# Softmax row minima of negated scores in one VectorE operation, two small operands moved to PSUM, and new issue orders in a four-layer graph network kernel

## The chip, the cores and the metric

The kernel runs on one core of a Trainium2 chip. The metric is the device time of one execution in microseconds; the time before is the median of three runs.

## The reference

For each of 16 batches of 512 nodes with 256 features, four layers follow one another, each on `relu(layernorm(x))` and each added to `x`. Cut to what matters:

```python
h = relu(layernorm(x)); x = x + hypergraph_conv_layer(h, adj)        # stage F of the kernel
h = relu(layernorm(x)); x = x + attention(h, nodemask, adj)          # end of F, and A
h = relu(layernorm(x)); x = x + pairwise_softmax_mix(h, adj)         # stage B
h = relu(layernorm(x)); x = x + graph_sage(h, adj)                   # stage B

# attention, 8 heads of 64:
dots = einsum('bhid,bhjd->bhij', q, k) * 64 ** -0.5
attn = softmax(where(mask, dots, -big)) * 0.33 + 0.33 * adj + 0.33 * exp(-adj)
# pairwise_softmax_mix: A = exp(leaky(8 * tanh((s_i + s_j) / 8))) * adj
out = (A / A.sum(-1)) * adj.sum(-1) @ x @ w
# graph_sage:
relu(concat(x, adj @ x / max(adj.sum(-1), 1e-6)) @ W.T)
```

## The kernel before

The work of a batch is cut into three stages, F, A and B, and these run as a pipeline over batches: a part holds stage F of one batch, A of the batch before it and B of the one before that. There are 18 parts; the first has F alone, the second F and A, the one before last A and B, the last B alone, and 14 have all three. Each engine takes its tasks in a fixed order: a letter string per engine (`ORDER`) says from which stream the next task is taken (S score, M max, I bias, E exp, H and L/W the two f16 pieces of a row tile, T its transpose, P the product with V, B the main tasks of stage B, F those of stage F). Products of all stages share four PSUM banks in rotation, so a product waits until the use four before it has been read out; scores have three banks of their own. For a row tile of scores, VectorE adds the mask and takes the row maximum, a second small operation scales and negates it, and ScalarE takes the exponential with that as bias.

Of the kernel before, what the change touches and what calls it, by code (L numbers as in the profile page):

```python
# [15 lines left out]
P = 128  # L16
# [41 lines left out]
def tiles(name, count, behind=None):  # L58

    tasks = []  # L60
    for t in range(count):
        tasks.append((name, t))
        if behind and t:
            tasks.append((behind, t - 1))
    return tasks + ([(behind, count - 1)] if behind else [])
# [19 lines left out]
    "Z": ("A", tiles("zv", NT)),  # L85
    "S": ("A", tiles("score", PAIR_TILES)),
    "M": ("A", tiles("max", 2 * PAIR_TILES)),
    "I": ("A", tiles("bias", PAIR_TILES)),
    "E": ("A", tiles("exp", 2 * PAIR_TILES)),
    "H": ("A", tiles("high", PAIR_TILES)),  # L90
    "L": ("A", [("low", k) for k in range(0, PAIR_TILES, 2)]),
# [16 lines left out]

ORDER = {
    "FA": {  # L110
        "sp": ("XBXTTJTTTTTTTTTTTTTTOOOJJJO"),
        "pool": ("GBKWWFWFWWBFWWWFOOBBBOOBKFKK"),
        "act": ("BJQBGFEEVHEQEBFHEEBZHQVEEQHEEVBFHVBEEBJFBBQHFQEZEZEEFFEFFHHBBZFBFBEHEBEHFFEEFFHFEFFF"
                "FEHFEEFHEFEFBEEHHFBFFFEEHJFOFFOBFFOOJBB"),
        "dve": ("FBMKMBBIMQBMIMMLVIMQMFIMMVQBBBILQMMVIFMVMLMQBMIBFMBBBBBQIKMFNBFIFKBFFFFFLBMFMIFMMFLI"
                "FFBFFFBFBFBFBBBMMBMBNLIMIMMMBIFBMKBFIFLFMMINFBFFFLBBBFFFFFFBFFFBBBNFFFFB"),
        "pe": ("BQBBBSBFFSVSQJKZSVBBSBQQBVFSVFSQSPPFQSPZZPFFBFFZSFFPSBBBFFFPFBBPSJKJPSSPBPFFBFFBSPBF"
                "BFFBFSBPKKFFFFPFFJFFPPPBFFBFBF"),
    },
    "FAB": {  # L120
        "sp": ("JJJJXTXTTTTTTTTTTTTTTTOOBOO"),
        "pool": ("KWKKKGFWFBWWBBWBBFWBWWFOOFOO"),
        "act": ("VVVEEQHEEVQJHQJJEEHEEJFEFGEFHHFFEQEZHQFEEQHFFFBZZZFBBEEHFEEBBBBHBFBEEBHEFBFFBEHEEFHF"
                "FFFEEHEEHFFBFFBEFEBHFFEFEBHBBBFOFOFOFFO"),
        "dve": ("VMMVIMMIVQMMLVIQMMQMKIBMKFIKLFBFBMBMBKBFBLIMBMQBFIMQMFQFFFFFFNLIMMFIBMBMFBMBBBIMLIMF"
                "BBBMBFFFFFIFFFMNMBLBBBBIBMMIBBBMLMFFMMFIFIBNFBFFLFFFFFFFFFFNBFBBFBBBBBFF"),
        "pe": ("VVSVSQSVQJSQJBSJKKJKSFFBPFFBKBFQPSZQQSFPPFSFFZZZFBBSFPSBBBBBSFPPSFFFPBBBPSBFPFFFSPFF"
                "FSFBPFBFPFFBBFFFFBBPPBPFBBFBFF"),
    },
    "AB": {  # L130
        "sp": ("JJJJTXTTTTTTTTTTTTTTTOOBXOO"),
        "pool": ("GWKKKFWKWBWWBBWBBBWWOOFOOFFF"),
        "act": ("VFVFEEFQHEVEQFHJFVEFJFQEHEEJHQEEHEEFQJHEFEHEZFFEFQFHFFBZEEFBBFHEEBBFBFEBFFHFBEBBZHEE"
                "HFFBFFZEBEHEGEEHEHBBBEEBHBBBFOFOOFOFFFF"),
        "dve": ("MFMIVFMVMFIMMQLVQFMIMIMVMFFKQIFBLKMMMMBBIIQLQMKFMBBILKBMBFBFFFBMNIFMMFMIMQFBFIBBFLFB"
                "FFBBFMFMFFFFBFFFIBNBMLBFMFMIFFMFFFBMMBBILBFFBFBIBBBNMMLBIBFBNFBFBBBBBBFF"),
        "pe": ("VFFSVSQSVQFJFSFJVQSBKJPSFFKQSBJQPBSKPKBFSFFFFFPFFFZFFFQFZFPSSBFPBBBBFBPFBSFSZPFFBSBZ"
                "PFSPBFBPSFPBPBBBBFBFFPPFBPBFBB"),
    },
}  # L140

# [48 lines left out]
def gnn_kernel(nc, x, adj, nodemask, W1, b1, gamma, beta, W2, b2, Wqkv, Wout, bout, w, a, W3, out):  # L190
    with ExitStack() as ctx:
# [3 lines left out]
        def sem(name):  # L195
            return ctx.enter_context(nc.semaphore(name))
# [55 lines left out]
        mbias = sb("mbias", [P, 2, NODES], BF16)  # L252
        escale = sb("escale", [P, 2, NT])
        rows = sb("rows", [P, ROW_SLOTS, 2, NODES])
        smax = sb("smax", [P, ROW_SLOTS, 2])
        nbias = sb("nbias", [P, ROW_SLOTS, 2])
        pieces = sb("pieces", [P, PIECE_SLOTS, 2, 2, NODES], F16)
        pt = sb("pt", [P, TURNED_SLOTS, 2, 2, NT, P], F16)
        esum = sb("esum", [P, 2, NT, 2])
# [70 lines left out]
        ln_moments = {n: sem(f"{n}_moments") for n in LNS}  # L330
        ln_scale = {n: sem(f"{n}_scale") for n in LNS}
        shared_done = sem("shared_done")
        nbias_done = sem("nbias_done")
        exp_done = sem("exp_done")
        high_done = sem("high_done")
        low_done = [sem(f"low_done{i}") for i in range(2)]
# [15 lines left out]
                 "x1": (by_dve, 4), "h1t": (by_dve, 2), "qk": (by_dve, 8), "v": (by_dve, 4), "zv": (by_act, 4),  # L352
                 "gz": (by_dve, 4), "wo": (by_dve, 4), "at": (by_act, 8), "sb": (by_act, 4), "h2t": (by_dve, 2),
                 "y": (by_dve, 4), "o2": (by_dve, 4), "h3t": (by_dve, 2), "zp": (by_act, 4),
                 "agg": (by_dve, 4)}

        def use_number(name, where):

# [222 lines left out]
        def _(act):  # L581
# [29 lines left out]
            def mask(b):  # L611

                if not b.before().exists():
                    act.wait_ge(s_const, 8)
                act.wait_ge(mask_in, b.nth(32, 32))
                if b.before(2).exists():
                    act.wait_ge(by_dve["max"], b.before(2).nth(2 * PAIR_TILES, 2 * PAIR_TILES))
                    act.wait_ge(nbias_done, b.before(2).nth(PAIR_TILES, PAIR_TILES))
                act.activation(mbias[:, b.slot], mrow8[:], ACT.Identity, bias=unmask[:], scale=MASKED).then_inc(mask_done, 1)
                act.activation(escale[:, b.slot], mcol8[:], ACT.Copy, scale=DIM_HEAD ** -0.5).then_inc(mask_done, 1)  # L620
                act.wait_ge(adj_in, b.nth(32, 32))
                if b.before().exists():
                    act.wait_ge(ready["dn"], b.before().nth(1, 1))
                act.activation(wcol2[:, :, 0], wcol[:], ACT.Copy).then_inc(wcol_done, 1)
# [102 lines left out]
            def exp(b, g):  # L727

                k, e = g // 2, g % 2
                p, t = k // NT, k % NT  # L730
                slot = b.nth(PAIR_TILES, k) % ROW_SLOTS
                act.wait_ge(nbias_done, b.nth(PAIR_TILES, k + 1))
                if p >= 2:
                    act.wait_ge(einv_done, b.nth(PAIRS, p - 1))
                elif b.before().exists():
                    act.wait_ge(einv_done, b.before().nth(PAIRS, p + 3))
                act.activation(rows[:, slot, e, :], rows[:, slot, e, :], ACT.Exp, bias=nbias[:, slot, e:e + 1],  # L737
                               scale=escale[:, b.slot, t:t + 1],
                               accum_out=esum[:, p % 2, t, e:e + 1]).then_inc(exp_done, 1)

            def high(b, k):
# [90 lines left out]
        def _(dve):  # L832
# [163 lines left out]
            def max_(b, g):  # L996

                k, e = g // 2, g % 2
                slot = b.nth(PAIR_TILES, k) % ROW_SLOTS
                dve.wait_ge(ready["score"], b.nth(PAIR_TILES, k + 1))  # L1000
                if e == 0 and b.nth(PAIR_TILES, k) >= ROW_SLOTS:
                    freed_by = b.nth(PAIR_TILES, k) - ROW_SLOTS
                    dve.wait_ge(low_done[freed_by % 2], freed_by // 2 + 1)
                if k == 0:
                    dve.wait_ge(mask_done, b.nth(4, 4))
                dve.sem_inc(dve_went, 1)
                dve.tensor_tensor_reduce(rows[:, slot, e, :], psS[b.nth(2 * PAIR_TILES, g) % 3][:], mbias[:, b.slot], 1.0, -3.4e38,  # L1007
                                         ALU.add, ALU.max, smax[:, slot, e:e + 1]).then_inc(by_dve["max"], 1)

            def bias(b, k):  # L1010

                t, slot = k % NT, b.nth(PAIR_TILES, k) % ROW_SLOTS
                dve.wait_ge(by_dve["max"], b.nth(2 * PAIR_TILES, 2 * k + 2))
                dve.tensor_scalar(nbias[:, slot], smax[:, slot], escale[:, b.slot, t:t + 1], -1.0, ALU.mult,  # L1014
                                  ALU.mult).then_inc(nbias_done, 1)

            def low(b, k):

# [58 lines left out]
            def o2(b, t):  # L1077
                s = slice(t, t + 1)
                dve.wait_ge(ready["o2"], b.nth(4, t + 1))
                dve.reciprocal(rden[:, s], bank_of(b, "o2", t)[:, D:D + 1]).then_inc(rden_done, 1)  # L1080
                dve.wait_ge(rden_done, b.nth(8, 2 * t + 1))
                dve.tensor_tensor(rden[:, s], rden[:, s], deg[:, b.index % 3, s], ALU.mult).then_inc(rden_done, 1)  # L1082
                dve.wait_ge(rden_done, b.nth(8, 2 * t + 2))
                dve.scalar_tensor_tensor(xb[:, t, :], bank_of(b, "o2", t)[:, 0:D], rden[:, s], xb[:, t, :],  # L1084
                                         ALU.mult, ALU.add).then_inc(by_dve["o2"], 1)

            def agg(b, t):
                dve.wait_ge(ready["agg"], b.nth(4, t + 1))
                dve.scalar_tensor_tensor(hb[:, t, :], bank_of(b, "agg", t)[:, 0:D], rdeg[:, b.index % 3, t:t + 1],
                                         hb[:, t, :], ALU.mult, ALU.add).then_inc(by_dve["agg"], 1)  # L1090

            def result(b, t):
                dve.wait_ge(by_dve["agg"], b.nth(4, t + 1))
                dve.scalar_tensor_tensor(hb[:, t, :], hb[:, t, :], 0.0, xb[:, t, :], ALU.max, ALU.add)\
                    .then_inc(sum_done, 1)

            def x_here(b, t):
# [11 lines left out]
            def x3_here(b, t):  # L1109
# [12 lines left out]
                ("F", "u"): low_columns("u", cols, U_SCALE), ("F", "h1t"): low_columns("h1t", cols, COL_SCALE),  # L1122
                ("B", "h3t"): low_columns("h3t", cols3, COL_SCALE),
                ("F", "w1"): w1, ("F", "z"): z, ("F", "m2"): m2, ("F", "x1"): x1, ("F", "qk"): qk, ("A", "qk"): qk,
                ("A", "v"): v, ("A", "max"): max_, ("A", "bias"): bias, ("A", "low"): low,
                ("A", "heads"): heads, ("B", "gz"): gz_, ("B", "wo"): wo_, ("F", "deg"): deg_, ("B", "y"): y,
                ("B", "h2t"): low_columns("h2t", cols3, COL_SCALE),
                ("B", "leaky"): leaky, ("B", "lnb2"): lnb2["moments"], ("B", "lnb2_stats"): lnb2["stats"],
# [301 lines left out]
```

## Time and profile before

| | |
|---|---|
| median of three runs | 1996.66 us (1991.42 to 1997.31) |
| profiled execution, own time | 1991.16 us |
| its span in the trace | 1989.4 us |
| TensorE busy | 1852.2 us, 93% of the span |
| ScalarE busy | 1557.5 us, 78% |
| VectorE busy | 1476.1 us, 74% |
| GpSimd busy | 808.8 us, 41% |
| TensorE busy in 300 to 400 us, and in 1500 to 1600 us | 98.39 us each |
| TensorE busy in the first 200 us, in four stretches of 50 | 20.80, 27.50, 42.24, 42.48 us |
| TensorE busy in 1800 to 1990 us, in stretches of 50, 50, 50, 40 | 48.42, 38.71, 28.81, 25.96 us |

TensorE's busy time in a stretch, beside the stretch's length, shows where it idles: hardly in the middle, much at both ends. The span is what the trace covers; the execution's own time is the one that compares with the median.

### The profile page before, as it was taken

To read this page: it belongs to the slowest core of one execution; us is meant where nothing else is said; L and a number is where in the kernel's file an instruction comes from. 1 tells how busy PE (TensorE), PEld (TensorE's weight loads), DVE (VectorE), ACT (ScalarE), POOL (GpSimd) and SP (SyncE) were. 2 spreads that over 40 slices of the span, in tenths; PEclk is the share of its full clock that TensorE was granted. 3 is DMA by queue.
4 is the path that set the end of the run, shared out by engine and by line. 5 is a ranking of instruction groups with operands and counts; after the bars stand their busy time and mean duration, and the time that the engine had idled before them with its cause. 6 is when DMAs were issued, how large, how long until landed. Compare 5 with 4: busy or idle time off the path is not lost.

```text
span 1989.4 us, 46615 instructions
## 1 busy us (share of the span) xinstructions
PE 1852.2 (93%) x16542; PEld 1269.4 (64%) x16542; DVE 1476.1 (74%) x3708; ACT 1557.5 (78%) x3065; POOL 808.8 (41%) x733
## 2 busy tenths in 40 slices
PE   4588999999999999999999999999999999999766
PEld 3346676666766666666766666676666667676554
DVE  4486887868687786868788786878878687887622
ACT  3487897979798797979889797978979797897722
POOL 2132534535343443534353353545345354434321
PEclk9899999999999999999999999999999999999888
DMA  5146656575475656556565655546565565656520
GB/s 126 33 70 112 137 93 134 92 126 107 90 139 94 140 91 140 86 103 129 86 145 92 140 88 123 105 84 142 97 140 91 124 104 83 143 99 116 103 64 11
DMA packets 671988, 210.07 MB, mean 106 GB/s; under 512 B 634640, under 2 KB 654736, under 8 KB 671760
## 3 DMA queue, kind: packets, MB, share of 16 engines
q1 hardware_dynamic: 671760, 207.09, 54.6%
q8 instruction: 135, 2.21, 0.5%
q14 instruction: 93, 0.76, 0.1%
HBM read 47.62 MB, written 8.39 MB: 28 GB/s over the span
## 4 chain that ended last, share of the span: by engine, by line
PE 64%; ACT 13%; DVE 12%; issue 7%; SPq 1%; POOL 1%; DMA 1%; ACTq 0%; DVEq 0%; POOLq 0%
PE bank L1181 18%; PE psS L1309 6%; PE bank L1336 6%; PE bank L1243 5%; PE psO L1327 5%; PE bank L1389 5%; ACT rows L737 4%; PE bank L1345 4%; PE bank L1261 3%; DVE pieces L1021 2%; DVE rden L1082 2%; PE bank L1271 2%; PE bank L1353 2%; PE bank L1208 2%; DVE xb L1084 1%
## 5 line engine op out<-in xcount | busy, mean ns | idle before, releaser
L554 POOL TENSOR_TENSOR pieces<-rows,pieces 128x1024 f16<-128x1024 f32 x128 | 273.6, 2137 | 407.8 <-ACT pieces L750 407.8
L737 ACT ACTIVATE rows<-rows,nbias,escale 128x512 f32<-128x512 f32 x512 | 411.4, 806 | 8.9 <-DVE nbias L1014 8.8
L1007 DVE CUSTOM_DVE_ANT_0 rows<-psS,mbias 128x512 f32<-128x512 f32 x512 | 342.0, 685 | 54.2 <-PE psS L1309 26.7
L750 ACT ACTIVATE pieces<-rows 128x1024 f16<-128x1024 f32 x256 | 267.9, 1053 | 2.5
L1327 PEld LDWEIGHTS psO<-vs,pt 128*128 128x128 f16 x6144 | 205.4, 98 | 40.9 <-issue 14.1
L1327 PE MATMUL psO<-vs,pt 128*128 128x64 f16 x6144 | 214.4, 193 | 3.0 <-DMA pt<-pieces 2.6
L1309 PE MATMUL psS<-qk 64*128 64x512 f16 x1536 | 210.4, 379 | 6.7 <-DVE smax L1007 5.9
L1181 PE MATMUL bank<-cols,wqks 128*128 128x512 f16 x768 | 185.1, 385 | 3.7 <-DVE cols L992 2.8
L548 POOL TENSOR_TENSOR th<-th,adjb 128x512 f32<-128x512 f32 x64 | 91.0, 1431 | 217.6 <-ACT th L767 217.6
L1021 DVE TENSOR_TENSOR pieces<-rows,pieces 128x1024 f16<-128x1024 f32 x128 | 157.4, 1229 | 16.6 <-ACT pieces L750 16.6
L572 POOL TENSOR_TENSOR th<-th,adjb 128x512 f32<-128x512 f32 x64 | 87.3, 1366 | 120.3 <-ACT th L801 120.3
L1181 PEld LDWEIGHTS bank<-cols,wqks 128*128 128x128 f16 x768 | 71.9, 99 | 95.1 <-issue 19.1
L1374 PE MATMUL bank<-yz,th 128*128 128x257 f32 x512 | 122.2, 392 | 7.4 <-POOL th L572 7.4
L560 POOL TENSOR_TENSOR opiece<-orow,opiece 128x512 f16<-128x512 f32 x64 | 76.4, 1204 | 115.0 <-ACT opiece L759 115.0
L1389 PE MATMUL bank<-yz,adjb 128*128 128x256 f32 x512 | 119.6, 382 | 0.9 <-ACT hb L819 0.9
L1336 PE MATMUL bank<-zs,th 128*128 128x256 f32 x512 | 119.7, 381 | 0.0
L1309 PEld LDWEIGHTS psS<-qk 64*128 64x128 f16 x1536 | 55.1, 94 | 100.6 <-issue 66.9
L1243 PE MATMUL bank<-w2t,rbuf 128*128 128x256 f32 x512 | 118.2, 385 | 1.0 <-ACT rbuf L681 1.0
L977 DVE SCALAR_TENSOR_TENSOR qk<-bank,wback,qk 128x512 f16<-128x512 f32 x128 | 95.8, 748 | 25.7 <-ACT qk L710 24.1
L1374 PEld LDWEIGHTS bank<-yz,th 128*128 128x128 f32 x512 | 96.4, 193 | 27.8 <-POOL th L572 8.1
L710 ACT ACTIVATE qk<-bank,wback 128x512 f16<-128x512 f32 x128 | 86.8, 678 | 26.7 <-PE bank L1181 26.7
L1243 PEld LDWEIGHTS bank<-w2t,rbuf 128*128 128x128 f32 x512 | 94.9, 190 | 18.9 <-issue 5.9
(183 smaller groups left out, 4139.9 us busy)
## 6 DMA issues: line engine op xcount, KB each, us to landing
rbuf<-in_adj_dram SPq DMA_DIRECT2D x16, 1024.0 KB, 6.3
adjb<-in_adj_dram SPq DMA_DIRECT2D x64, 256.0 KB, 3.5
xs<-in_x_dram SPq DMA_DIRECT2D x16, 512.0 KB, 4.8
pt<-pieces SPq DMA_TRANSPOSE x512, 3.2
out_dram<-hb SPq DMA_DIRECT2D x16, 512.0 KB, 3.2
mrow<-in_nodemask_dram SPq DMA_DIRECT2D x16, 64.0 KB, 7.2
th<-in_L_gnn_W_dram SPq DMA_DIRECT2D x2, 512.0 KB, 9.1
adjb<-in_L_gnn_W_qkv_dram SPq DMA_DIRECT2D x4, 256.0 KB, 5.2
```

Source lines behind the costliest of these rows:

```text
L554: pool.tensor_tensor(pieces[:, n % PIECE_SLOTS, 1], rows[:, n % ROW_SLOTS], pieces[:, n % PIECE_SLOTS, 0], ALU.subtract).then_inc(low_done ...
L737: act.activation(rows[:, slot, e, :], rows[:, slot, e, :], ACT.Exp, bias=nbias[:, slot, e:e + 1], scale=escale[:, b.slot, t:t + 1], accum_ ...
L750: act.activation(pieces[:, n % PIECE_SLOTS, 0], rows[:, n % ROW_SLOTS], ACT.Copy).then_inc(high_done, 1)
L1007: dve.tensor_tensor_reduce(rows[:, slot, e, :], psS[b.nth(2 * PAIR_TILES, g) % 3][:], mbias[:, b.slot], 1.0, -3.4e38, ALU.add, ALU.max, sm ...
L1021: dve.tensor_tensor(pieces[:, n % PIECE_SLOTS, 1], rows[:, n % ROW_SLOTS], pieces[:, n % PIECE_SLOTS, 0], ALU.subtract).then_inc(low_done[ ...
L1181: last = pe.matmul(out_, stationary(i, f), moving(j, f), start=(n == 0), stop=(n == len(steps) - 1))
L1243: last = pe.matmul(out_[:, 0:D], rbuf[:, t, h * P:(h + 1) * P], w2t[:, h, :], start=(h == 0), stop=(h == HD - 1))
L1309: last = pe.matmul(psS[(first + e) % 3][:], qk16[half, 0, i, p, t * P:(t + 1) * P], qk16[half, 1, j, p, :], start=(n == 0), stop=(n == len ...
L1327: last = pe.matmul(to, pt[:, n % TURNED_SLOTS, i, e, j, :], vs[:, j, 2 * p + e, c, :], start=(m == 0), stop=(m == len(steps) - 1))
L1336: last = pe.matmul(out_[:, 0:D], th[:, t, j * P:(j + 1) * P], zs[:, j, :], start=(j == 0), stop=(j == NT - 1))
L1374: last = pe.matmul(out_[:, 0:D + 1], th[:, t, j * P:(j + 1) * P], yz[:, j, 0:D + 1], start=(j == 0), stop=(j == NT - 1))
L1389: last = pe.matmul(out_[:, 0:D], adjb[:, t, j * P:(j + 1) * P], yz[:, j, 0:D], start=(j == 0), stop=(j == NT - 1))
```

## The change

The mask addition and the row reduction take the scale as well: `rows` now holds the negated, scaled scores and the reduction is a minimum, whose result serves ScalarE directly as the bias of `exp(-rows + lowest)`; the separate bias operation goes. In `o2` the reciprocal is put into a free PSUM column, from which the degree product reads it. `agg` leaves its sum in PSUM, where `result` reads it, and the bank is released by `result`. The strings of order are new, and all three kinds of part have the same one (tasks of an absent stage are skipped).

```diff
...
     "FAB": {
-        "sp": ("JJJJXTXTTTTTTTTTTTTTTTOOBOO"),
-        "pool": ("KWKKKGFWFBWWBBWBBFWBWWFOOFOO"),
+        "sp": ("JJJJXXTTTTTTTTTTTTTTTTOOBOO"),
+        "pool": ("KWKKKFWGFBWWBBBWBFWBWWFOOFOO"),
...
-        "pe": ("VVSVSQSVQJSQJBSJKKJKSFFBPFFBKBFQPSZQQSFPPFSFFZZZFBBSFPSBBBBBSFPPSFFFPBBBPSBFPFFFSPFF"
-                "FSFBPFBFPFFBBFFFFBBPPBPFBBFBFF"),
+        "pe": ("VVSVSVSQJQSQJSBKJKSJFFBKFFKBBPQSZQQSPPFPSFFFFZZZFBBSFBBSBBBPFSFFFPSBBPPBBPSFFPFFPSFF"
+                "FFSBBPFFFFBPBFFFFBBPPBPFBBFBFF"),
     },
...
-                 "agg": (by_dve, 4)}
+                 "agg": ({"agg": sum_done}, 4)}
...
-                act.activation(escale[:, b.slot], mcol8[:], ACT.Copy, scale=DIM_HEAD ** -0.5).then_inc(mask_done, 1)
+                act.activation(escale[:, b.slot], mcol8[:], ACT.Copy, scale=-DIM_HEAD ** -0.5).then_inc(mask_done, 1)
...
-                act.wait_ge(nbias_done, b.nth(PAIR_TILES, k + 1))
+                act.wait_ge(by_dve["max"], b.nth(2 * PAIR_TILES, g + 1))
...
-                act.activation(rows[:, slot, e, :], rows[:, slot, e, :], ACT.Exp, bias=nbias[:, slot, e:e + 1],
-                               scale=escale[:, b.slot, t:t + 1],
+                act.activation(rows[:, slot, e, :], rows[:, slot, e, :], ACT.Exp, bias=lowest[:, slot, e:e + 1],
+                               scale=-1.0,
...
-                dve.tensor_tensor_reduce(rows[:, slot, e, :], psS[b.nth(2 * PAIR_TILES, g) % 3][:], mbias[:, b.slot], 1.0, -3.4e38,
-                                         ALU.add, ALU.max, smax[:, slot, e:e + 1]).then_inc(by_dve["max"], 1)
-
-            def bias(b, k):
-
-                t, slot = k % NT, b.nth(PAIR_TILES, k) % ROW_SLOTS
-                dve.wait_ge(by_dve["max"], b.nth(2 * PAIR_TILES, 2 * k + 2))
-                dve.tensor_scalar(nbias[:, slot], smax[:, slot], escale[:, b.slot, t:t + 1], -1.0, ALU.mult,
-                                  ALU.mult).then_inc(nbias_done, 1)
+                dve.tensor_tensor_reduce(rows[:, slot, e, :], psS[b.nth(2 * PAIR_TILES, g) % 3][:], mbias[:, b.slot],
+                                         escale[:, b.slot, k % NT:k % NT + 1], 3.4e38,
+                                         ALU.add, ALU.min, lowest[:, slot, e:e + 1]).then_inc(by_dve["max"], 1)
...
-                dve.reciprocal(rden[:, s], bank_of(b, "o2", t)[:, D:D + 1]).then_inc(rden_done, 1)
+                dve.reciprocal(bank_of(b, "o2", t)[:, D + 1:D + 2], bank_of(b, "o2", t)[:, D:D + 1]).then_inc(rden_done, 1)
...
-                dve.tensor_tensor(rden[:, s], rden[:, s], deg[:, b.index % 3, s], ALU.mult).then_inc(rden_done, 1)
+                dve.tensor_tensor(rden[:, s], bank_of(b, "o2", t)[:, D + 1:D + 2], deg[:, b.index % 3, s], ALU.mult)\
+                    .then_inc(rden_done, 1)
...
-                dve.scalar_tensor_tensor(hb[:, t, :], bank_of(b, "agg", t)[:, 0:D], rdeg[:, b.index % 3, t:t + 1],
+                dve.scalar_tensor_tensor(bank_of(b, "agg", t)[:, 0:D], bank_of(b, "agg", t)[:, 0:D], rdeg[:, b.index % 3, t:t + 1],
                                          hb[:, t, :], ALU.mult, ALU.add).then_inc(by_dve["agg"], 1)
...
-                dve.scalar_tensor_tensor(hb[:, t, :], hb[:, t, :], 0.0, xb[:, t, :], ALU.max, ALU.add)\
+                dve.scalar_tensor_tensor(hb[:, t, :], bank_of(b, "agg", t)[:, 0:D], 0.0, xb[:, t, :], ALU.max, ALU.add)\
```

## Rows read from the trace of the kernel before

**Rows 1.** TensorE's waits from 200 to 1800 us: in total, times, longest.

```profile
PE bank L1236 <- DVE xb L1084: 21.7, 14, 1.6
```

**Rows 2.** The chain that ended last, around 960 us: start, duration, what.

```profile
962.58 1.92 DVE rden L1082
964.52 0.49 DVE xb L1084
965.15 0.63 PE bank L1236 x4
```

**Rows 3.** VectorE's groups by line, over the whole span: busy us, mean ns, idle before.

```profile
L1014 DVE TENSOR_SCALAR nbias<-smax,escale 128x2 f32<-128x2 f32 x256 | 77.5, 303 | 1.3
L1094 DVE SCALAR_TENSOR_TENSOR hb<-hb,xb 128x256 f32<-128x256 f32 x64 | 50.8, 814 | 0.0
...
L1082 DVE TENSOR_TENSOR rden<-rden,deg 128x1 f32<-128x1 f32 x64 | 35.0, 547 | 2.2
...
L1089 DVE SCALAR_TENSOR_TENSOR hb<-bank,rdeg,hb 128x256 f32<-128x256 f32 x64 | 30.4, 476 | 25.6 <-PE bank L1389 25.6
...
L1080 DVE RECIPROCAL rden<-bank 128x1 f32<-128x1 f32 x64 | 10.2, 159 | 6.1 <-PE bank L1374 6.1
```

More of the change, by code:

```diff
@@ L87 @@
     "M": ("A", tiles("max", 2 * PAIR_TILES)),
-    "I": ("A", tiles("bias", PAIR_TILES)),
     "E": ("A", tiles("exp", 2 * PAIR_TILES)),
@@ L110 @@
     "FA": {
[L111 to L118, printed above, removed]
+        "sp": ("JJJJXXTTTTTTTTTTTTTTTTOOBOO"),
@@ new lines @@
+        "pool": ("KWKKKFWGFBWWBBBWBFWBWWFOOFOO"),
+        "act": ("VVEVEHVEEQEQJHQJEEEJHJEEFFHFFGHEEFQHEQZEQHFEFEFFBZZZFBBHEFEBEBHBBEBHBFBFEBFEBFEHEFHF"
+                "FFFEEHFEEFFBFHBBEFEFEFFHEHBBBBFOFFOFOFO"),
+        "dve": ("VMVMMVMMMVLQQMMQMMKFBKFBLKBFMMKBBBBBMLMBQMMQFQFFFFFFFFNMMLFBBMMFMBMBBBLFBBBMFFFBFFFF"
+                "FBMBMNMBLBBBBBBMMMFFLFMFMBBNFFMFFLFFFFFFFFFBNBBFBBFBBBFF"),
+        "pe": ("VVSVSVSQJQSQJSBKJKSJFFBKFFKBBPQSZQQSPPFPSFFFFZZZFBBSFBBSBBBPFSFFFPSBBPPBBPSFFPFFPSFF"
+                "FFSBBPFFFFBPBFFFFBBPPBPFBBFBFF"),
@@ L119 @@
     },
     "FAB": {
-        "sp": ("JJJJXTXTTTTTTTTTTTTTTTOOBOO"),
-        "pool": ("KWKKKGFWFBWWBBWBBFWBWWFOOFOO"),
[L123 to L126, printed above, removed]
-        "pe": ("VVSVSQSVQJSQJBSJKKJKSFFBPFFBKBFQPSZQQSFPPFSFFZZZFBBSFPSBBBBBSFPPSFFFPBBBPSBFPFFFSPFF"
-                "FSFBPFBFPFFBBFFFFBBPPBPFBBFBFF"),
+        "sp": ("JJJJXXTTTTTTTTTTTTTTTTOOBOO"),
@@ new lines @@
+        "pool": ("KWKKKFWGFBWWBBBWBFWBWWFOOFOO"),
+        "act": ("VVEVEHVEEQEQJHQJEEEJHJEEFFHFFGHEEFQHEQZEQHFEFEFFBZZZFBBHEFEBEBHBBEBHBFBFEBFEBFEHEFHF"
+                "FFFEEHFEEFFBFHBBEFEFEFFHEHBBBBFOFFOFOFO"),
+        "dve": ("VMVMMVMMMVLQQMMQMMKFBKFBLKBFMMKBBBBBMLMBQMMQFQFFFFFFFFNMMLFBBMMFMBMBBBLFBBBMFFFBFFFF"
+                "FBMBMNMBLBBBBBBMMMFFLFMFMBBNFFMFFLFFFFFFFFFBNBBFBBFBBBFF"),
+        "pe": ("VVSVSVSQJQSQJSBKJKSJFFBKFFKBBPQSZQQSPPFPSFFFFZZZFBBSFBBSBBBPFSFFFPSBBPPBBPSFFPFFPSFF"
+                "FFSBBPFFFFBPBFFFFBBPPBPFBBFBFF"),
@@ L129 @@
     },
     "AB": {
[L131 to L138, printed above, removed]
+        "sp": ("JJJJXXTTTTTTTTTTTTTTTTOOBOO"),
@@ new lines @@
+        "pool": ("KWKKKFWGFBWWBBBWBFWBWWFOOFOO"),
+        "act": ("VVEVEHVEEQEQJHQJEEEJHJEEFFHFFGHEEFQHEQZEQHFEFEFFBZZZFBBHEFEBEBHBBEBHBFBFEBFEBFEHEFHF"
+                "FFFEEHFEEFFBFHBBEFEFEFFHEHBBBBFOFFOFOFO"),
+        "dve": ("VMVMMVMMMVLQQMMQMMKFBKFBLKBFMMKBBBBBMLMBQMMQFQFFFFFFFFNMMLFBBMMFMBMBBBLFBBBMFFFBFFFF"
+                "FBMBMNMBLBBBBBBMMMFFLFMFMBBNFFMFFLFFFFFFFFFBNBBFBBFBBBFF"),
+        "pe": ("VVSVSVSQJQSQJSBKJKSJFFBKFFKBBPQSZQQSPPFPSFFFFZZZFBBSFBBSBBBPFSFFFPSBBPPBBPSFFPFFPSFF"
+                "FFSBBPFFFFBPBFFFFBBPPBPFBBFBFF"),
@@ L254, in gnn_kernel @@
         rows = sb("rows", [P, ROW_SLOTS, 2, NODES])
-        smax = sb("smax", [P, ROW_SLOTS, 2])
-        nbias = sb("nbias", [P, ROW_SLOTS, 2])
+        lowest = sb("lowest", [P, ROW_SLOTS, 2])
         pieces = sb("pieces", [P, PIECE_SLOTS, 2, 2, NODES], F16)
@@ L332, in gnn_kernel @@
         shared_done = sem("shared_done")
-        nbias_done = sem("nbias_done")
         exp_done = sem("exp_done")
@@ L617, in mask @@
                     act.wait_ge(by_dve["max"], b.before(2).nth(2 * PAIR_TILES, 2 * PAIR_TILES))
-                    act.wait_ge(nbias_done, b.before(2).nth(PAIR_TILES, PAIR_TILES))
                 act.activation(mbias[:, b.slot], mrow8[:], ACT.Identity, bias=unmask[:], scale=MASKED).then_inc(mask_done, 1)
-                act.activation(escale[:, b.slot], mcol8[:], ACT.Copy, scale=DIM_HEAD ** -0.5).then_inc(mask_done, 1)
+                act.activation(escale[:, b.slot], mcol8[:], ACT.Copy, scale=-DIM_HEAD ** -0.5).then_inc(mask_done, 1)
                 act.wait_ge(adj_in, b.nth(32, 32))
@@ L1124, in _ @@
                 ("F", "w1"): w1, ("F", "z"): z, ("F", "m2"): m2, ("F", "x1"): x1, ("F", "qk"): qk, ("A", "qk"): qk,
-                ("A", "v"): v, ("A", "max"): max_, ("A", "bias"): bias, ("A", "low"): low,
+                ("A", "v"): v, ("A", "max"): max_, ("A", "low"): low,
                 ("A", "heads"): heads, ("B", "gz"): gz_, ("B", "wo"): wo_, ("F", "deg"): deg_, ("B", "y"): y,
```

## The prediction

> TensorE bounds the kernel: 98.4 of 100 us in the stretches from 200 to 1800 us, with matmuls back to back. In these 1600 us it waits for one thing alone, once a batch: gt's first transposes (L1236) need a bank that o2 holds until VectorE has written xb, 14 times, 21.7 us in all [rows 1]. The chain of waits shows why: the degree product rden*deg, an operation on one element per partition, took 1.92 us there, the scaled sum 0.49 us after it, and then L1236 started [rows 2]. Over the run that product averages 547 ns, while the reciprocal beside it, which reads PSUM, takes 159 ns [rows 3].
>
> The change lets the product read PSUM. I estimate it near the reciprocal's 160 to 220 ns, without the long cases; that takes about 1.7 us from the wait in each batch, more than the wait's 1.55 us. The new TensorE order also puts one score more between the last o2 and gt. Off the path, VectorE loses the 256 bias operations (77.5 us), some 0.33 us of each of 64 last sums (814 ns against 476 for the like sum that reads a bank), and 24 us of degree products [rows 3]: about 120 us of 1476. That buys slack, not time, as TensorE is the limit.
>
> So the sum for the steady parts is at most 21.7 us; I count 18. The first and last 200 us are looser: TensorE idles about 67 and 48 us there by its busy times. The parts with two stages lose orders of their own and take the three-stage one with a stage left out. I count 4 us lost there.
>
> The strongest other way: the borrowed order makes TensorE wait for stage chains in those two parts, 10 to 15 us in each, which outweighs the steady gain: about 2004 us.
>
> I predict 1982 us, range 1967 to 1997; faster 0.68, same 0.19, slower 0.13.

## The result and the profile after

The kernel takes 1964.06 us, median of four runs (1960.79 to 1968.65), against 1994.67 us (1991.42 to 1997.31) for the kernel before: ratio 0.9849, 95% interval [0.9822, 0.9875]. The profiled executions span 1962.4 and 1989.4 us, 27.0 us apart.

The head of the page of the changed kernel (busy us, share of the span, instructions):

```profile
PE 1847.6 (94%) x16542; PEld 1272.0 (65%) x16542; DVE 1409.7 (72%) x3452; ACT 1503.7 (77%) x3065; POOL 791.7 (40%) x733
```

TensorE's waits in the changed kernel from 200 to 1760 us (total, times, longest); this answers to [rows 1]:

```profile
PE psO L1318 <- DMA pt<-pieces: 4.7, 6, 1.2
PE psS L1300 <- DVE lowest L1003: 0.9, 1, 0.9
```

The wait at `gt` (TensorE's first transposes behind `o2`, which need the PSUM bank that `o2` still holds) is gone; 5.6 us of other waits stand in its place. VectorE's groups of the changed kernel that answer to [rows 3], the reduction with the scale in it, and a clamp of the node degrees (`rdeg`) that the change leaves alone (busy us, mean ns, idle before):

```profile
L1003 DVE CUSTOM_DVE_ANT_0 rows<-psS,mbias,escale 128x512 f32<-128x512 f32 x512 | 371.9, 746 | 98.7 <-PE psS L1300 72.5 <-POOL pieces L551 22.4 <-issue 0.8
...
L1085 DVE SCALAR_TENSOR_TENSOR hb<-bank,xb 128x256 f32<-128x256 f32 x64 | 25.2, 414 | 0.0
...
L1051 DVE TENSOR_SCALAR rdeg<-deg 128x4 f32<-128x4 f32 x16 | 15.6, 976 | 0.6
...
L1072 DVE TENSOR_TENSOR rden<-bank,deg 128x1 f32<-128x1 f32 x64 | 10.1, 158 | 2.2
```

The degree product fell from 547 to 158 ns, the last sum from 814 to 414 ns, the bias operation is gone; the reduction itself grew from 685 to 746 ns, and the clamp from 213 to 976 ns.

By the first `z` product of each batch (a matmul of stage F that runs right behind `gt`) the run divides into three stretches. Start: to the first `z` product of batch 2. Middle: from there to `z` of batch 15, thirteen three-stage parts. End: from there on. Thirteen of the 14 waits at `gt` lie in the middle, the first one in the start.

| | start | middle, per part | end | span |
|---|---|---|---|---|
| before | 278.7 | 114.76 | 218.8 | 1989.4 |
| changed | 279.5 | 113.19 | 211.4 | 1962.4 |
| difference | +0.8 | -1.57, 13 times: -20.4 | -7.4 | -27.0 |

**Why the product was long.** VectorE and GpSimd of the kernel before, around the fourth product of a batch (timeline: start, duration, engine, line, operation):

```profile
962.32 2.16 POOL L554 TENSOR_TENSOR pieces<-rows,pieces 128x1024 f16<-128x1024 f32 x1 [4.37 <-ACT pieces L750]
962.39 0.16 DVE L1080 RECIPROCAL rden<-bank 128x1 f32<-128x1 f32 x1
...
962.58 1.91 DVE L1082 TENSOR_TENSOR rden<-rden,deg 128x1 f32<-128x1 f32 x1
...
964.52 0.48 DVE L1084 SCALAR_TENSOR_TENSOR xb<-bank,rden,xb 128x256 f32<-128x256 f32 x1
...
965.15 0.30 PE L1236 MATMUL bank<-ident,rbuf 128*128 128x128 f32 x1 [1.55 <-DVE xb L1084]
```

GpSimd's piece operation started at 962.32 and ended at 964.48 us; the product started 0.26 us into it and ended 0.01 us after it. Over the whole trace of before, 16 of the 64 products started while a GpSimd tensor operation ran: mean 1708 ns. Fourteen of these, the fourth of each batch but the last two, took 1.90 to 1.91 us and a fifteenth 0.5 us, and all fifteen ended 12 to 19 ns after the GpSimd operation; the sixteenth started 35 ns before its end and took 159 ns. The other 48 took 159 ns, 161 at most. The last sum of a batch (`result`, 256 elements per partition, two SBUF inputs) shows the same by who came first: 996 ns on average in the 44 cases in which GpSimd ran already, 409 ns in the 14 in which VectorE had started before it. Forms that read a PSUM operand (reciprocal, scaled sum, mask and maximum) differ by at most 13 ns on average with and without GpSimd beside them. The Trainium skill (SBUF — State Buffer, section "Who interferes with whom") says that a VectorE instruction with two SBUF inputs contends with a GpSimd instruction that reads SBUF. The same section calls such contention an exclusive lock and says that issue order decides who blocks. These numbers agree: 1.9 us against 159 ns, and 996 against 409 ns by who came first.

**The end.** Stage A of the last batch beside stage B of the one before it (from the last batch's first score to its first `gz` product, a matmul of stage B) shrank from 110.0 to 102.1 us. TensorE's four largest waits in that stretch (total, times, longest), first before (1807.4 to 1917.4 us), then changed (1788.7 to 1890.8 us):

```profile
PE bank L1353 <- DMA adjb<-in_adj_dram: 8.7, 1, 8.7
PE bank L1271 <- ACT hb L807: 5.3, 1, 5.3
PE bank L1181 <- DVE hbt L992: 3.4, 2, 1.9
PE psS L1309 <- DVE smax L1007: 2.1, 2, 1.1
```

```profile
PE bank L1344 <- DMA adjb<-in_adj_dram: 8.6, 1, 8.6
PE psS L1300 <- DVE lowest L1003: 4.5, 2, 3.4
PE psO L1318 <- DMA pt<-pieces: 3.1, 2, 2.7
PE bank L1172 <- DVE hbt L988: 2.0, 2, 1.0
```

The 5.3 us in which TensorE waited for the last layer norm's rows (`hb`) went; a wait of 3.1 us for transposed pieces came, and that for score banks grew from 2.1 to 4.5 us. Each engine's busy time in this stretch (length; then busy of PE, PEld, DVE, ACT, POOL; granted clock; DMA share; GB/s), before and changed:

```profile
1807.40:1917.40 110.00, 88.70 (x808) 59.29 (x809) 65.88 (x162) 74.13 (x142) 38.32 (x31) 0.90 0.61 118
```

```profile
1788.70:1890.80 102.10, 83.83 (x804) 57.44 (x804) 61.71 (x146) 69.83 (x142) 38.38 (x31) 0.94 0.67 124
```

Of the 7.9 us, 3.0 are idle time of TensorE (21.3 to 18.3) and 4.9 busy time of the stretch's matmuls, at a mean granted clock of 0.94 in place of 0.90. In the kernel before, the granted clock averaged 0.54 from 1880 to 1890 us, near the lower of its two levels (1.2 of 2.4 GHz); TensorE was idle for those 5.3 us from 1878.2 to 1883.5 us, and the clock fell in that idle time.

### The profile page after: what moved, and what is told of

It reads as the page before. It is cut to its first block, busy times and chain, and to the rows that moved or that the text cites. A ratio compares the mean times of both kernels' runs of the same rounds, so it can differ in the third digit from the quotient of the medians.

```text
span 1962.4 us, 46359 instructions
## 1 busy us (share of the span) xinstructions
PE 1847.6 (94%) x16542; PEld 1272.0 (65%) x16542; DVE 1409.7 (72%) x3452; ACT 1503.7 (77%) x3065; POOL 791.7 (40%) x733
## 4 chain that ended last, share of the span: by engine, by line
PE 77%; ACT 7%; DVE 5%; issue 4%; DMA 3%; SPq 2%; POOL 1%; ACTq 0%; DVEq 0%; POOLq 0%
PE bank L1172 22%; PE psS L1300 8%; PE psO L1318 7%; PE bank L1234 6%; PE bank L1327 6%; PE bank L1380 5%; PE bank L1336 4%; PE bank L1365 3%; PE bank L1252 3%; DMA pt<-pieces 3%; PE bank L1262 2%; ACT rows L733 2%; PE bank L1344 2%; PE bank L1243 1%; PE bank L1210 1%
## 5 line engine op out<-in xcount | busy, mean ns | idle before, releaser
L1003 DVE CUSTOM_DVE_ANT_0 rows<-psS,mbias,escale 128x512 f32<-128x512 f32 x512 | 371.9, 746 | 98.7 <-PE psS L1300 72.5
L733 ACT ACTIVATE rows<-rows,lowest 128x512 f32<-128x512 f32 x512 | 365.8, 719 | 40.2 <-DVE lowest L1003 40.1
L545 POOL TENSOR_TENSOR th<-th,adjb 128x512 f32<-128x512 f32 x64 | 81.9, 1280 | 203.9 <-ACT th L763 203.9
L569 POOL TENSOR_TENSOR th<-th,adjb 128x512 f32<-128x512 f32 x64 | 85.8, 1352 | 144.4 <-ACT th L797 144.4
L1080 DVE SCALAR_TENSOR_TENSOR bank<-bank,rdeg,hb 128x256 f32<-128x256 f32 x64 | 31.5, 493 | 113.5 <-PE bank L1380 113.5
```

## The experiments

Stretches are those of the table above; "two-stage end" is the stretch of 110.0 us before and 102.1 us changed.

**The product alone.** The kernel before with

```diff
-                dve.reciprocal(rden[:, s], bank_of(b, "o2", t)[:, D:D + 1]).then_inc(rden_done, 1)
+                dve.reciprocal(bank_of(b, "o2", t)[:, D + 1:D + 2], bank_of(b, "o2", t)[:, D:D + 1]).then_inc(rden_done, 1)
-                dve.tensor_tensor(rden[:, s], rden[:, s], deg[:, b.index % 3, s], ALU.mult).then_inc(rden_done, 1)
+                dve.tensor_tensor(rden[:, s], bank_of(b, "o2", t)[:, D + 1:D + 2], deg[:, b.index % 3, s], ALU.mult)\
+                    .then_inc(rden_done, 1)
```

> The kernel before, with the degree product alone changed (the reciprocal goes to PSUM and the product reads it there); orders, bias operation and the last sum are as before. Theory (the fourth product of each batch, 1.9 us long where a GpSimd operation runs beside it, holds the bank that gt waits for): the product takes about 160 ns in all 64 cases, the wait at gt goes, a three-stage part falls from 114.75 to 113.2 us, the run gains 20 to 22 us (ratio 0.989 to 0.990), and the part without F stays at 110 us. Rival 1 (the new orders hide the wait): the part stays at 114.7 us, ratio 1.00. Rival 2 (VectorE is freed by the bias operations that go): the part stays within 0.4 us of 114.75, ratio 0.997 to 1.00.

Measured: 1971.93 us, ratio 0.9892 [0.9877, 0.9908]. Product 158 ns; a part 113.46 us (113.0 to 113.2 in ten of thirteen, 114.1 to 115.5 in three); start 278.8, end 216.9, two-stage end 108.2 us. Its waits of TensorE from 200 to 1750 us:

```profile
PE bank L1237 <- DVE xb L1085: 3.6, 2, 1.8
```

The theory holds, both rivals for the middle fall: 21 of the 31 us come from this edit, with old orders and the bias operation in place. The two waits that are left, 1.8 us each, lie in two of the three long parts. There the bias operation, 128x2 in SBUF, met the same GpSimd operation and took 2.17 us in place of some 0.22 (timeline of the first):

```profile
727.67 2.17 DVE L1014 TENSOR_SCALAR nbias<-smax,escale 128x2 f32<-128x2 f32 x1
727.69 2.13 POOL L554 TENSOR_TENSOR pieces<-rows,pieces 128x1024 f16<-128x1024 f32 x1 [4.37 <-ACT pieces L750]
...
730.78 0.30 PE L1237 MATMUL bank<-ident,rbuf 128*128 128x128 f32 x1 [1.80 <-DVE xb L1085]
```

The third long part shows no wait; the granted clock averaged 0.99 in it.

**The product put back.** The changed kernel with that edit undone.

> The changed kernel, with the reciprocal and the degree product back in SBUF. Theory: if the fourth product still meets a GpSimd operation, it takes 1.9 us again, the part goes back to 114.3 to 114.8 us, and the run keeps only the 7 us that it gained at its end (ratio 0.993 to 0.996 to the kernel before). Rival 1 (the new orders alone hide the wait): the part stays at 113.2 us, ratio 0.985. Rival 2 (freed VectorE): the same as rival 1.

Measured: 1993.83 us, ratio 1.0005 [0.9992, 1.0017]. A part takes 115.06 us, more than either side expected; the end keeps its gain (212.3 us), the start loses 4.4 us to the kernel before (283.1). Its product, and its waits of TensorE from 200 to 1750 us:

```profile
L1072 DVE TENSOR_TENSOR rden<-rden,deg 128x1 f32<-128x1 f32 x64 | 46.6, 728 | 2.2
```

```profile
PE bank L1226 <- DVE xb L1074: 18.5, 13, 1.4
PE psS L1299 <- DVE lowest L1003: 6.5, 13, 0.9
```

In the new orders the product meets GpSimd twice in most batches: the first and fourth take 1215 and 1376 ns on average, the second and third 160. The same wait comes back in each of thirteen parts, 1.4 us of it. New orders and a freed VectorE don't hide it.

**GpSimd's piece held back.** The kernel before; the product stays in SBUF, and the one GpSimd operation beside it starts later:

```diff
             def low(b, k):
 
                 n = b.nth(PAIR_TILES, k)
+                if k == 11 and 1 <= b.index <= 14:
+                    pool.wait_ge(by_dve["o2"], b.before().nth(4, 4))
                 pool.wait_ge(high_done, b.nth(PAIR_TILES, k + 1))
```

> The kernel before, with one wait more on GpSimd: in the 14 three-stage parts its sixth piece operation (L554, which started 0.26 us before the fourth degree product) starts only after the fourth scaled sum of that batch. Product, orders and all else are as before. Theory (the product is long because a GpSimd operation runs beside it): the fourth product takes about 160 ns with both operands in SBUF, TensorE's wait at gt goes, a part falls from 114.75 to 113.0 to 113.5 us, ratio 0.988 to 0.992. Rival (the fourth product is long for a reason of its own, its operands or the results ahead of it): it stays at 1.9 us and the part at 114.7 us or more, ratio 1.00.

Measured: 1967.41 us, ratio 0.9865 [0.9848, 0.9882]; a part 113.01 us, steady to 0.2 us; start 283.3, end 217.5 us. The timeline around the fourth product:

```profile
958.40 0.16 DVE L1084 TENSOR_TENSOR rden<-rden,deg 128x1 f32<-128x1 f32 x1
958.60 0.48 DVE L1086 SCALAR_TENSOR_TENSOR xb<-bank,rden,xb 128x256 f32<-128x256 f32 x1
...
959.16 2.14 POOL L556 TENSOR_TENSOR pieces<-rows,pieces 128x1024 f16<-128x1024 f32 x1 [5.41 <-DVE xb L1086]
```

The product takes 0.16 us where GpSimd isn't running beside it, with its operands unchanged, and the whole gain of the middle comes with one added wait. That the collision, and not the operand's place as such, cost the time is shown.

**The old orders.** The changed kernel with the three orders of the kernel before, without their bias letters; of the strings VectorE's of the three-stage parts is shown, joined to one line.

```diff
     "FAB": {
...
-        "dve": ("VMVMMVMMMVLQQMMQMMKFBKFBLKBFMMKBBBBBMLMBQMMQFQFFFFFFFFNMMLFBBMMFMBMBBBLFBBBMFFFBFFFFFBMBMNMBLBBBBBBMMMFFLFMFMBBNFFMFFLFFFFFFFFFBNBBFBBFBBBFF"),
+        "dve": ("VMMVMMVQMMLVQMMQMKBMKFKLFBFBMBMBKBFBLMBMQBFMQMFQFFFFFFNLMMFBMBMFBMBBBMLMFBBBMBFFFFFFFFMNMBLBBBBBMMBBBMLMFFMMFFBNFBFFLFFFFFFFFFFNBFBBFBBBBBFF"),
...
```

> The changed kernel with the orders of the kernel before, all three of them, their bias letters taken out. Theory: the wait at gt is gone without the new orders, a three-stage part takes 113.2 us, and the part without F goes back to 110 us, since the gain there comes from its order; ratio 0.988 to 0.990. Rival 1 (orders hide the wait): the part is 114.3 us or more, ratio 0.996 to 1.00. Rival for the end: the part without F gains by the shorter VectorE and ScalarE work, and takes 102 to 104 us here too, ratio 0.985.

Measured: 1968.93 us, ratio 0.9871 [0.9851, 0.9890]; a part 113.10 us; start 282.4, end 216.1, two-stage end 106.2 us. So the orders give nothing in the middle. At the end, of the 7.9 us gained, the operations alone give 3.8, and the order, with these operations, the other 4.1. Neither side's expected number for the end (110, or 102 to 104) was met.

**The orders alone.** The kernel before with the new strings, a bias letter behind every second maximum; where the letter goes is my choice. The same string is shown.

```diff
     "FAB": {
...
-        "dve": ("VMMVIMMIVQMMLVIQMMQMKIBMKFIKLFBFBMBMBKBFBLIMBMQBFIMQMFQFFFFFFNLIMMFIBMBMFBMBBBIMLIMFBBBMBFFFFFIFFFMNMBLBBBBIBMMIBBBMLMFFMMFIFIBNFBFFLFFFFFFFFFFNBFBBFBBBBBFF"),
+        "dve": ("VMVMIMVMIMMIVLQQMMIQMMIKFBKFBLKBFMMIKBBBBBMLMIBQMMIQFQFFFFFFFFNMMILFBBMMIFMBMIBBBLFBBBMFFFBFFFFFBMIBMNMIBLBBBBBBMMIMFFLFMIFMBBNFFMIFFLFFFFFFFFFBNBBFBBFBBBFF"),
...
```

> The kernel before with the new orders alone, a bias letter put behind every second maximum; all operations as before. Theory: the fourth product meets a GpSimd operation or not as the order has it; if it does, the part stays at 114.3 to 114.8 us, and only the part without F gains, 110 to about 102 us: ratio 0.995 to 0.997. Rival 1 (the orders hide the wait): the part takes 113.2 us and the ratio is 0.985 to 0.987. Rival for the end (freed engines): the part without F stays at 108 to 110 us, ratio 1.00.

Measured: 2072.72 us, ratio 1.0395 [1.0377, 1.0414]; a part 119.45 us, two-stage end 110.6 us, start 297.9. Both theory and rival were wrong: alone, the new orders cost 79 us, and they gain nothing at the two-stage end. The largest waits of TensorE from 200 to 1750 us:

```profile
PE bank L1227 <- ACT rbuf L666: 25.1, 13, 1.9
PE psS L1300 <- DVE smax L998: 13.8, 13, 1.1
PE bank L1252 <- ACT hb L810: 9.8, 12, 0.8
```

**The bias operation put back.** The changed kernel (new orders, product and last sum from PSUM) with maximum, bias operation and exponential as before, the letters as in the run of the orders alone.

```diff
-                dve.tensor_tensor_reduce(rows[:, slot, e, :], psS[b.nth(2 * PAIR_TILES, g) % 3][:], mbias[:, b.slot],
-                                         escale[:, b.slot, k % NT:k % NT + 1], 3.4e38,
-                                         ALU.add, ALU.min, lowest[:, slot, e:e + 1]).then_inc(by_dve["max"], 1)
+                dve.tensor_tensor_reduce(rows[:, slot, e, :], psS[b.nth(2 * PAIR_TILES, g) % 3][:], mbias[:, b.slot], 1.0, -3.4e38,
+                                         ALU.add, ALU.max, smax[:, slot, e:e + 1]).then_inc(by_dve["max"], 1)
...
+                dve.tensor_scalar(nbias[:, slot], smax[:, slot], escale[:, b.slot, t:t + 1], -1.0, ALU.mult, ALU.mult)
```

> The changed kernel with the bias operation back (maximum, then the small scaling operation, a letter behind every second maximum; exponential as before); the new orders, the product from PSUM and the last sum from PSUM stay. Theory (the new orders are laid for a VectorE without these 16 operations a part, 303 ns each in the kernel before, 4.8 us a part): the part goes from 113.19 to 115 us or more, though the product is short, with waits behind VectorE and ScalarE; ratio 1.00 to 1.03 to the kernel before. Rival (the new orders alone were slow, 119.45 us a part, because the degree product and the last sum stayed in SBUF): the part takes at most 113.6 us, ratio 0.985 to 0.988.

Measured: 2044.26 us, ratio 1.0249 [1.0232, 1.0266]; a part 117.33 us, product 158 ns. ScalarE's exponentials wait for the bias operation, in the costliest groups of this run (line, engine, operation; busy, mean ns; idle before):

```profile
L728 ACT ACTIVATE rows<-rows,nbias,escale 128x512 f32<-128x512 f32 x512 | 413.1, 810 | 140.6 <-DVE nbias L1005 140.6
```

Of the 6.26 us per part between the new orders alone (119.45) and the changed kernel (113.19), 4.14 come back with the single-operation minimum and 2.12 with the two PSUM operands. So the new orders need the chain from score to exponential without the bias operation. Why is open in part: in this run, and with the new orders alone, the bias operation was itself held behind GpSimd once in every three-stage part (1.67 to 1.98 us, ending 22 to 28 ns behind it). No run separates that from the length of the chain.

## Why the prediction was right in its mechanism and missed the size

The main cause of the gain is one collision per batch that the change removes. In the kernel before, the fourth degree product of 14 of the 16 batches, one element per partition with both operands in SBUF, started while a GpSimd subtraction of 2.16 us was running, and took 1.9 us in place of 0.16. TensorE, which shows no other wait from 200 to 1800 us, waited 1.55 us for the bank behind it, 14 times. With the product's operand moved to PSUM and nothing else changed, the kernel took 1971.93 us against 1993.31 (ratio 0.9892, interval [0.9877, 0.9908]). That is 21 of the 31 us. With the product put back into SBUF in the otherwise changed kernel, the whole gain went: 1993.83 us, ratio 1.0005; there the product met GpSimd twice in most batches. With the product left in SBUF and that one GpSimd operation held until it was past, the kernel before took 1967.41 us, ratio 0.9865 [0.9848, 0.9882].

- *The prediction read the wait at `gt`, TensorE's first transposes behind the product, as the price (21.7 us in 14 times), and the long product as its reason; it counted 18 us.* Right, and a little low. A part with all three stages fell from 114.76 to 113.19 us, 20.4 us in the thirteen parts from the first `z` matmul of batch 2 to that of batch 15. One of the 14 waits lies ahead of them.
- *The prediction estimated the product at 160 to 220 ns when it reads PSUM.* It took 158 ns, all 64 times within 157 to 160. The prediction spoke of "long cases" without saying what made them; the timeline did: all fifteen of 0.5 us or more ended 12 to 19 ns after a GpSimd operation.
- *The prediction gave the new TensorE order a share, one score more between the last `o2`, which holds the bank, and `gt`, which needs it.* Wrong. In those orders, with the product in SBUF, the wait is still there, 18.5 us in 13 times, and the part takes 115.06 us; with the old orders and all new operations the part takes 113.10 us.
- *The prediction took the freed VectorE time, about 120 us, for slack and not time.* Nearly right in the middle. VectorE's busy time fell by 66 us (1476.1 to 1409.7). The prediction put two terms at nothing: the reduction with the scale cost 29.9 us more (342.0 to 371.9), and a clamp of 128x4 degrees (`rdeg`) 12.2 us more (3.4 to 15.6), as the new orders let it start during a GpSimd operation, 14 times at 1.09 us. With old orders all the new operations give a part of 113.10 us, no better than the 113.01 us that the held GpSimd operation gives. But for the new orders this slack is a condition: with the bias operation put back into them the kernel took 2044.26 us (ratio 1.0249), with all operations as before 2072.72 us (1.0395). In both the bias operation was held behind GpSimd for some 1.97 us in nearly every part; how much of the loss that is, no run separates.
- *The prediction counted 4 us lost in the parts with two stages, since they take the three-stage order with a stage left out.* This is the step that failed, in sign. From the first `z` matmul of batch 15 to its end the run gained 7.4 us. Up to that of batch 2 it lost 0.8 us (279.5 against 278.7), though one of the 14 waits went there too; that is no clear loss, since kernels with the old orders took 278.7 to 283.3 us for this stretch. The part of stages A and B alone fell from 110.0 to 102.1 us; with the product alone changed it takes 108.2, with all operations and the old orders 106.2 us, and with the new orders and the old operations 110.6. So the new operations give 3.8 us of the 7.9, and the order the other 4.1, but only together with them. In the trace, TensorE's wait of 5.3 us for the last layer norm is filled with stage A's products, and the stretch's matmuls take 4.9 us less busy time at a mean granted clock of 0.94 against 0.90.
- *The prediction's strongest other way, the borrowed order costing 10 to 15 us in each of the two parts,* didn't come.

With the two ends mis-sized by 10.6 us (6.6 gained where 4 were counted lost) and the middle by 2.4, the sum of 14 became 27.0 us between the two profiled executions. The medians stand 30.6 us apart. The 3.6 us beyond the spans are not traced to a cause: before's profiled execution (1991.16 us) is one of its quicker ones. The 14 us were taken from 1996.66 us, the median of three executions, which a fourth brought to 1994.67.

Closed by stretches, what the change has beyond the product: the changed kernel's span is 8.2 us shorter than that with the product alone (1970.6 us): 5.5 from the `z` product of batch 15 on (216.9 to 211.4), 3.5 in the thirteen parts before it (113.46 to 113.19 each), less 0.7 up to batch 2. With the product alone, ten of the thirteen parts take 113.0 to 113.2 us and three take 114.1 to 115.5. In two of these TensorE waited 1.8 us for the same bank again, because the bias operation met the GpSimd subtraction and took 2.17 us; the change removes that operation and so this case too. The third shows no wait, at a mean granted clock of 0.99.

## What to carry to other kernels

When a small operation on the chain of waits has a mean far above its usual time, look at its longest cases and at what ran on the other engines in the same microseconds: here a product of 128 elements took 1.9 us once per batch. Moving one SBUF operand to PSUM, or starting the other engine's operation a microsecond later, gave a like gain (1971.93 and 1967.41 us). Then look again: with the product out of the way, the bias operation was held in the same place twice in thirteen parts. And orders are laid for a set of durations: judged without the operations that they were laid for, the new ones cost 79 us; with them they gained some 5 us in the medians, with intervals that overlap.

## What the runs showed of the hardware that was not expected

A VectorE operation with two tensor inputs in SBUF that starts during a GpSimd tensor operation is held until that one is done, however small it is: 1905 ns for the degree product, one element per partition, which ends 12 to 19 ns behind the GpSimd operation. The last sum of a batch (256 elements) ends some 280 ns behind it, and the leaky operation of stage B (512 elements) some 547 ns. The bias operation, which scales two elements per partition in SBUF, was held as well (2251 ns at the longest, some 220 otherwise). Statistics, reciprocals and row reductions, which read one SBUF tensor, were not: with and without GpSimd beside them they differ by at most 9 ns on average.

A mask addition and row reduction over 512 elements takes 746 ns as a minimum with the scale read from memory per partition, and 685 ns as a maximum with a constant scale; no run has one of the two differences alone. An exponential over 512 elements with per-partition bias takes 719 ns with a constant scale and 806 ns with one read per partition; here the change moved that cost from ScalarE to VectorE, 61 ns for 87.

The GpSimd side shows the other direction. The leaky operation of VectorE (L1074) took 685 ns in the 15 cases in which it started before the GpSimd operation that it met, and that operation (L572) then took 1587 to 1601 ns, against 1262 to 1292 in the 33 cases that met no leaky operation. Where GpSimd was first, 16 times, the leaky operation took 1187 ns on average.
